# A decoder layer on one core: the first projections and the first attended head pair issued from one table of steps

**Profiler page.** How to read it: one execution, slowest core, us unless ns; L and a number is a source line. 1 busy time by engine, 2 the same in 40 slices (tenths; PEclk the granted TensorE clock), 3 DMA queues, 4 the chain that set the end, 5 groups by cost and what they waited for, 6 DMA issues and landing times. The chain is left out here.

```text
span 630.2 us, 14212 instructions
## 1 busy us (share of the span) xinstructions
PE 589.2 (93%) x4426; PEld 502.9 (80%) x4426; DVE 484.5 (77%) x1118; ACT 380.1 (60%) x1181; POOL 283.8 (45%) x325
## 2 busy tenths in 40 slices
PE   6797999999999999999999999886779999999997
PEld 5666888988988888888888888775558778877776
DVE  6974986986986986987887887668567877876765
ACT  4065557567567567567666575756675676667363
POOL 3462563763754664665565474455741111211000
PEclk9898999999999999999999999998799999999999
DMA  8100200200100110010020000600000000000000
GB/s 267 66 0 1 86 1 1 83 0 0 64 19 0 40 44 0 20 63 0 0 83 0 18 2 0 236 34 2 1 3 3 10 11 10 3 11 10 4 10 18
DMA packets 10316, 19.29 MB, mean 31 GB/s; under 512 B 2336, under 2 KB 5920, under 8 KB 10144
## 3 DMA queue, kind: packets, MB, share of 16 engines
q1 hardware_dynamic: 10272, 18.74, 8.7%
HBM read 17.55 MB, written 1.05 MB: 30 GB/s over the span
## 5 line engine op out<-in xcount | busy, mean ns | idle before, releaser
L799 POOL TENSOR_TENSOR sa_qe<-sa_ex,sa_enz 128x256 f32<-128x256 f32 x32 | 23.4, 730 | 84.9 <-ACT sa_ex L700 84.9
L726 ACT ACTIVATE sa_v<-bank 128x256 f32<-128x256 f32 x64 | 24.5, 383 | 60.2 <-PE bank L173 60.0
L171 PE MATMUL bank<-ht_hi,sa_qk_hi 128*128 128x512 f32 x128 | 55.6, 435 | 0.0
L171 PE MATMUL bank<-sa_vg_hi,ht_hi 128*128 128x512 f32 x128 | 52.8, 413 | 1.3 <-DVE sa_rope_sin L642 0.6
L793 POOL TENSOR_TENSOR sa_qt<-sa_rope_cos,sa_rope_sin 128x512 f32<-128x512 f32 x32 | 41.2, 1288 | 26.9 <-DVE sa_rope_sin L642 25.7
L700 ACT ACTIVATE sa_ex<-sa_okb,sa_minus_top 128x64 f32<-128x64 f32 x128 | 42.9, 339 | 15.1 <-DVE sa_minus_top L596 15.1
L640 DVE TENSOR_TENSOR sa_rope_cos<-bank,con 128x512 f32<-128x512 f32 x64 | 43.9, 685 | 9.7 <-PE bank L173 9.5
L173 PE MATMUL bank<-ht_hi,sa_qk_lo 128*128 128x512 f32 x128 | 51.0, 399 | 0.0
L172 PE MATMUL bank<-ht_lo,sa_qk_hi 128*128 128x512 f32 x128 | 50.7, 396 | 0.0
L173 PE MATMUL bank<-sa_vg_hi,ht_lo 128*128 128x512 f32 x128 | 50.6, 395 | 0.0
L172 PE MATMUL bank<-sa_vg_lo,ht_hi 128*128 128x512 f32 x128 | 50.5, 394 | 0.0
(11 more groups left out here) (210 smaller groups left out, 1875.5 us busy)
## 6 DMA issues: line engine op xcount, KB each, us to landing
sa_qk_raw<-in_wqk SPq DMA_DIRECT2D x8, 512.0 KB, 5.0
sa_vg_raw<-in_wvg SPq DMA_DIRECT2D x8, 512.0 KB, 3.3
sa_wo_raw<-in_wo SPq DMA_DIRECT2D x8, 256.0 KB, 3.6
xf_w_raw<-in_w SPq DMA_DIRECT2D x2, 640.0 KB, 10.2
xf_w_raw<-in_w SPq DMA_DIRECT2D x1, 1152.0 KB, 8.6
xs<-in_x SPq DMA_DIRECT2D x2, 512.0 KB, 4.6
hn<-in_w SPq DMA_DIRECT2D x2, 512.0 KB, 4.4
out<-xs SPq DMA_DIRECT2D x8, 128.0 KB, 1.7
```

The source lines that it names most:

```text
L171: pe.matmul(out, w_hi, m_hi, start=first, stop=False)
```

**Old kernel.**

| | us |
|---|---|
| median of 3 runs | 633.55 (632.15 to 635.58) |
| the profiled execution, its time | 632.11 |
| span of its profile | 630.2 |
| TensorE busy | 589.2 (93%) |
| VectorE busy | 484.5 (77%) |
| ScalarE busy | 380.1 (60%) |
| GpSimd busy | 283.8 (45%) |
| mean granted TensorE clock | 0.981 |

**Task.**

```python
# reference, cut
x = x + attn(layernorm(x))          # slot attention, below
x = x + xattn(layernorm(x), ctx, pos)   # axial rotary: cos/sin of pos * freqs
x = x + ffn(layernorm(x))           # 8 experts, top 2, and a shared one
...
q, k = rope(hs @ Wq.T), rope(hs @ Wk.T)            # per head      QK
v, g = hs @ Wv.T, hs @ Wg.T                        #               VG
s = clip(hs @ Ws1.T @ Ws2.T + bs2, -32, 32)        # [T, 64]       ST, SN
es = exp(s); enz = exp(-cumlogsumexp(s))           #               CS
A  = tril(q @ k.T * DK ** -0.5)                    #               A
qv = softmax(enz * (A @ es))                       #               E, T
W2 = tril((qv * enz) @ es.T)                       #               W
o  = W2 @ v                                        #               O
o_g = o * rsqrt(mean(o * o) + EPS) * g_norm * g * sigmoid(g)   #   OT
return o_g @ Wo.T                                  #               Y
```

**Patch.** The first projections and the turn that attends pair 0 (with the projections of pair 1) are taken out of the loop and issued from one table of steps per engine, (step, number, pair), with pair -1 for the first projections; the loop runs over pairs 1 to 5. In the table, steps of pair 0's attention stand among the first projections, and rounds of a table keep their banks by a plan. For round 0 each kind of projection (QK, ST, SN, VG, CS) has a semaphore of its own for filled and drained, so that the engines may take the kinds in different orders. The rotary steps are in the tables: angles (RA) first on VectorE, the sine (RS) on ScalarE after VG 2, the tables (RT) on VectorE ahead of QK 4. E now also waits for `es`, W for `es_t`. Some buffers are laid out in another order, and cross-attention's tables for its first turn and its last turns are written out in the order they had. Code for projections held back to the last pair (`LATE`) is there, with values (8) by which none is.

```diff
+LATE = {"VG": 8, "QK": 8}
+def apart(r, f):
+    return isinstance(r, int) and (r == 0 or r == PAIRS - 1 and is_late(f))
+def count_apart(r, f):
+    return f[1] + 1 - (LATE[f[0]] if r else 0)
+COUNTS = {"QK": 8, "ST": 2, "SN": 2, "VG": 8, "CS": 2}
+APART = [(0, step) for step in COUNTS] + [(PAIRS - 1, step) for step in LATE if LATE[step] < 8]
...
-DVE_FIRST = [("QK", 0), ("SN", 0), ("QK", 1), ("ST", 0), ("SN", 1), ("QK", 2), ("QK", 3), ("VG", 0), ("QK", 4),
-    ("VG", 1), ("QK", 5), ("VG", 2), ("QK", 6), ("VG", 3), ("ST", 1), ("VG", 4), ("VG", 5), ("QK", 7), ("VG", 6),
-    ("VG", 7)]
...
+H_PE = [("QK", 0, -1), ("QK", 1, -1), ("VG", 0, -1), ("QK", 2, -1), ("ST", 0, -1), ("QK", 3, -1), ("QK", 4, -1),
+    ("QK", 5, -1), ("VG", 1, -1), ("VG", 2, -1), ("SN", 0, -1), ("QK", 6, -1), ("QK", 7, -1), ("ST", 1, -1),
+    ("SN", 1, -1), ("VG", 3, -1), ("A", 0, 0), ("VG", 4, -1), ("VG", 5, -1), ("A", 1, 0), ("VG", 6, -1),
+    ("VG", 7, -1), ("E", 0, 0), ("CS", 0, -1), ("QK", 0, 0), ("E", 1, 0), ("A", 2, 0), ("SN", 0, 0), ("QK", 1, 0),
+    ("T", 0, 0), ("CS", 1, -1), ("E", 2, 0), ("A", 3, 0), ("T", 1, 0), ("ST", 0, 0), ("SN", 1, 0), ("W", 0, 0),
...
+H_DVE = [("RA", 0, -1), ("QK", 0, -1), ("QK", 1, -1), ("VG", 0, -1), ("QK", 2, -1), ("ST", 0, -1), ("QK", 3, -1),
+    ("VG", 1, -1), ("VG", 2, -1), ("SN", 0, -1), ("SN", 1, -1), ("RT", 0, -1), ("QK", 4, -1), ("A", 0, 0),
+    ("VG", 3, -1), ("ST", 1, -1), ("VG", 4, -1), ("QK", 5, -1), ("VG", 5, -1), ("QK", 6, -1), ("A", 1, 0),
+    ("VG", 6, -1), ("VG", 7, -1), ("QK", 7, -1), ("E", 0, 0), ("QK", 0, 0), ("E", 1, 0), ("SN", 0, 0), ("A", 2, 0),
...
+H_ACT = [("VG", 0, -1), ("W2P", 0, -1), ("VG", 1, -1), ("VG", 2, -1), ("RS", 0, -1), ("SN", 0, -1), ("VG", 3, -1),
+    ("SN", 1, -1), ("VG", 4, -1), ("QKHI", 0, -1), ("W2P", 0, 0), ("VG", 5, -1), ("ST", 0, -1), ("VG", 6, -1),
+    ("VG", 7, -1), ("CS", 0, -1), ("VGHI", 0, 0), ("E", 0, 0), ("E", 1, 0), ("T", 0, 0), ("SN", 0, 0), ("CS", 1, -1),
...
-def every_turn(engine, run, before_loop=lambda: None):
-    run(-1, attend=False, project=True, split_qk=True, split_vg=False)
-    before_loop()
-    with engine.Fori(0, PAIRS - 2) as i:
-        run(i, attend=True, project=True, split_qk=True, split_vg=True)
+FILLING = ("QK", "ST", "SN", "VG", "CS")
+ATTENDING = {("A", 0): (2,), ("E", 0): (3,), ("T", 0): (4,), ("W", 0): (5, 6), ("W", 1): (7,), ("O", 0): (6,), ("O", 1): (7,)}
+def head_plan():
+    plan, last = {}, dict.fromkeys(range(8))
+    for step, n, i in head_steps(H_PE):
+        if step in FILLING:
+            place = len(plan)
+            number = place % 8 if place < SPREAD else place % 2
+            plan[step, n, i] = number, last[number]
+            last[number] = (i + 1, (step, n))
+    return plan
+def every_turn(engine, head, run, banks, extra=(), before=lambda step, n, i: None):
+    plan = head_plan()
+    for step, n, i in head_steps(head):
+        before(step, n, i)
+        if step in dict(extra):
+            dict(extra)[step]()
+        else:
+            run(i, attend=i >= 0, project=True, split_qk=True, only=[(step, n)],
+                given=banks[plan[step, n, i][0]] if step in FILLING else None)
+    with engine.Fori(1, PAIRS - 2) as i:
+        run(i, attend=True, project=True, split_qk=True)
...
+    fill_apart = {(r, n): sem(f"fill{r}_{n}") for r, n in APART}
+    drain_apart = {(r, n): sem(f"drain{r}_{n}") for r, n in APART if n != "CS"}
+    def wait_filled(engine, r, f):
+        if apart(r, f):
+            engine.wait_ge(fill_apart[r, f[0]], count_apart(r, f))
+        else:
+            engine.wait_ge(fill, filled(r, f))
...
                 elif step == "E":
                     pe.wait_ge(masked, at(i, g))
+                    pe.wait_ge(es_done, 2 * i + g // 2 + 1)
...
                 elif step == "W":
                     pe.wait_ge(qet_done, at(i, g))
+                    pe.wait_ge(es_t_done, 2 * i + g // 2 + 1)
...
-        return every_turn(pe, run)
+        def head_waits(step, n, i):
+            if step in FILLING:
+                number, previous = plan[step, n, i]
+                if previous is not None:
+                    wait_drained(pe, *previous)
+                elif number in (4, 5):
+                    pe.wait_ge(u_full_done, number - 3)
+            for number in ATTENDING.get((step, n), ()):
+                wait_drained(pe, *last_fill(number))
+        return every_turn(pe, H_PE, run, banks, before=head_waits)
...
-        return every_turn(dve, run, before_loop=lambda: (rotary.vector_angles(dve), rotary.vector_tables(dve)))
+        return every_turn(dve, H_DVE, run, banks, {"RA": lambda: rotary.vector_angles(dve), "RT": lambda: rotary.vector_tables(dve)})
...
-        return every_turn(act, run, before_loop=lambda: rotary.scalar(act))
+        return every_turn(act, H_ACT, run, banks, {"RS": lambda: rotary.scalar(act)})
```

More of the change, by code:

```diff
@@ L84, in at, with is_late, place_of @@
     return 4 * i + g + 1 + LEAD
[L87 to L95, removed]
+LATE = {"VG": 8, "QK": 8}
+def is_late(f):
+    return f[1] >= LATE.get(f[0], 8)
+PLACE_LAST = {f: n for n, f in enumerate([f for f in FILLS if not is_late(f)])}
+def apart(r, f):
+    return isinstance(r, int) and (r == 0 or r == PAIRS - 1 and is_late(f))
+def place_of(r, f):
+    return PLACE_LAST[f] if isinstance(r, int) and r == PAIRS - 1 else PLACE[f]
 def filled(r, f):
-    return NFILL * r + PLACE[f] + 1
+    return NFILL * r + place_of(r, f) + 1
 def drained(r, f):
-    return NDRAIN * r + PLACE[f] + 1
+    return NDRAIN * r + place_of(r, f) + 1
+def count_apart(r, f):
+    return f[1] + 1 - (LATE[f[0]] if r else 0)
+COUNTS = {"QK": 8, "ST": 2, "SN": 2, "VG": 8, "CS": 2}
+APART = [(0, step) for step in COUNTS] + [(PAIRS - 1, step) for step in LATE if LATE[step] < 8]
 PE_ORDER = [("A", 0), ("QK", 0), ("E", 0), ("A", 1), ("SN", 0), ("E", 1), ("A", 2), ("T", 0), ("QK", 1), ("A", 3),
@@ L140, with turns @@
 PROJECTING = {"QK", "VG", "ST", "SN", "CS", "W2P", "VGHI", "VGLO", "QKHI", "QKLO"}
[L143 to L147, removed]
+def turns(order, i, split_qk):
+    for step, n in order:
+        if isinstance(i, int) and i == PAIRS - 2 and is_late((step, n)):
             continue
-        if (project if step in PROJECTING else attend):
+        if split_qk or step not in ("QKHI", "QKLO"):
@@ L150, in turns, with head_steps @@
             yield step, n
-def every_turn(engine, run, before_loop=lambda: None):
-    run(-1, attend=False, project=True, split_qk=True, split_vg=False)
-    before_loop()
-    with engine.Fori(0, PAIRS - 2) as i:
-        run(i, attend=True, project=True, split_qk=True, split_vg=True)
-    run(PAIRS - 2, attend=True, project=True, split_qk=False, split_vg=True)
-    def last_pair(step, n):
-        run(PAIRS - 1, attend=True, project=False, split_qk=False, split_vg=False, only=[(step, n)])
+def head_steps(order):
+    yield from order
@@ new lines, in last_fill, with last_pair @@
+def last_fill(number):
+    return [(i + 1, (step, n)) for (step, n, i), (bank_, _) in head_plan().items() if bank_ == number][-1]
+def every_turn(engine, head, run, banks, extra=(), before=lambda step, n, i: None):
[9 more added lines that the diff above has]
+        run(i, attend=True, project=True, split_qk=True)
+    run(PAIRS - 2, attend=True, project=True, split_qk=False)
+    def last_pair(step, n, ps=None):
+        if step in PROJECTING:
+            run(PAIRS - 2, attend=True, project=True, split_qk=False, only=[(step, n)], given=ps)
+        else:
+            run(PAIRS - 1, attend=True, project=False, split_qk=False, only=[(step, n)])
@@ L317, in slot_attention @@
     qk_hi, qk_lo = sb("qk_hi", [P, KC, 512], F32R), sb("qk_lo", [P, KC, 512], F32R)
-    vg_hi, vg_lo = sb("vg_hi", [P, KC, 512], F32R), sb("vg_lo", [P, KC, 512], F32R)
+    rope_cos, rope_sin = sb("rope_cos", [P, 2, HALF]), sb("rope_sin", [P, 2, HALF])
     ws1_raw, ws1_hi, ws1_lo = sb("ws1_raw", [P, KC, P]), sb("ws1_hi", [P, KC, P], F32R), sb("ws1_lo", [P, KC, P], F32R)
@@ L321, in slot_attention @@
     us = sb("us", [P, ALL], F32R)
-    rope_cos, rope_sin = sb("rope_cos", [P, 2, HALF]), sb("rope_sin", [P, 2, HALF])
-    th, st, sn = sb("th", [P, 2, 2 * DK]), sb("st", [P, 2, HALF]), sb("sn", [P, 2, HALF])
+    st, sn = sb("st", [P, 2, HALF]), sb("sn", [P, 2, HALF])
     es_hi, es_lo, tri_r = sb("es_hi", [P, 2, HALF], F32R), sb("es_lo", [P, 2, HALF], F32R), sb("tri_r", [P, TOK], F32R)
     log_cs = sb("log_cs", [P, 2, HALF])
+    places["late"] = nc.sbuf_base
+    vg_hi, vg_lo = sb("vg_hi", [P, KC, 512], F32R), sb("vg_lo", [P, KC, 512], F32R)
+    th = sb("th", [P, 2, 2 * DK])
     places["scores"] = nc.sbuf_base
@@ L360, in slot_attention, with wait_drained @@
     fill, drain, summed = sem("fill"), sem("drain"), sem("summed")
+    fill_apart = {(r, n): sem(f"fill{r}_{n}") for r, n in APART}
[3 more added lines that the diff above has]
+            engine.wait_ge(fill_apart[r, f[0]], count_apart(r, f))
+        else:
+            engine.wait_ge(fill, filled(r, f))
```

(137 more changed lines are left out.)

35 lines of the change are left out of this document (7 added, 28 removed), and 61 rows, old and new, of tables (H_ACT, H_DVE, H_PE, H_POOL).

**Predicted.** The prediction took TensorE, unfed from 16 to 70 us, to lose 8.67 us idle and at most 5.1 us of clock, together 13.8 us; about two thirds won back gives 633.55 - 9 = 624.5 us, range 619 to 630.5.

**Effect.** New time over old: 0.9898, so faster.

| | before | after |
|---|---|---|
| median, us | 632.61 (629.08 to 635.58, 6 runs) | 626.17 (624.78 to 627.46, 6 runs) |
| ratio, 95% interval | | 0.9898 (0.9875 to 0.992) |
| profiled execution, its time / span, us | 632.11 / 630.2 | 624.78 / 623.0 |
| TensorE busy; mean granted clock | 589.2 us; 0.981 | 583.9 us; 0.992 |

The account below looks back on a forecast made before the run.

Parts of the forecast that it names:

- From 16 to 70 us TensorE is not fed: Before the loop, TensorE idles 8.67 us, and the lowered clock costs at most 5.1 us more.
- the 9 of 13.8 us: From 16 to 70 us, about two thirds of idle time and lowered clock won back, since VectorE can hardly come earlier.
- The two waits that the prediction named: Before the loop: SN's 3.33 us for `us` filled by QK and VG; the first E's 3.14 us should vanish.
- leave the steady loop as it is: Loop turns after pair 0: no change in time, TensorE being 99% busy at clock 1.00 in a steady stretch.
- The way to the other side: Pair 0: held in-order queues cost four groups 3.14 us each, the clock about 5 us; 637.4 us, slower at 0.06.

**Why the prediction was right, and what it had not seen.**

- The direction and the time were right: forecast 624.5 us (9 us faster, range 619 to 630.5), measured 626.17, 6.4 us faster, a ratio of 0.9898 (0.9875 to 0.992). In the profiled executions (7.2 us) the gain is two terms of opposite sign, and 0.5 us of rest: about 11.4 us won up to the end of pair 0, and about 4.7 us lost in the loop. The forecast had 9 for the first and nothing for the second, so that it came this close partly by luck.

- "From 16 to 70 us TensorE is not fed: 8.67 us idle, at most 5.1 us of lowered clock" held, and more of it came back than the 9 of 13.8 us that the prediction took. Up to the end of pair 0, idle time fell from 8.67 to 2.36 us and the mean granted clock rose from 0.94 to 1.00, worth 5.3 us; pair 0 ended at 92.41 us instead of 103.84. The prediction took only two thirds because VectorE, busy 13.45 of 14 us in 16:30, could hardly come earlier there. VectorE is as busy there after the change (13.51 us), but TensorE is busy for all 14.00 us instead of 10.67: in the new order it has work there that does not need VectorE's `us`.

- Main cause of the win: steps of pair 0 among the first projections. With every step of the first projections put back ahead of pair 0, order, semaphores and rotary steps as changed, pair 0 ended at 103.15 us and the kernel took 635.5 us (1.0043, 1.002 to 1.0066). So with this order 103.15 - 92.41 = 10.7 of the 11.4 us hang on the interleaving. That does not show that no other order could win them without it: in this run TensorE waited 4.40 us for GpSimd ahead of CS 1, which this order leaves late.

- The two waits that the prediction named (3.33 us of SN for the operand `us` that VectorE makes, 3.14 us of E behind the sine) did vanish, but taking them away is not by itself worth their time. With only the rotary steps moved in the old kernel, and the loop's table load put by hand at the turn's start, where it was, E's wait fell to 0.23 us, and yet the kernel took 632.05 us (0.9988, 0.9965 to 1.0011): VectorE, already behind, did the angles and tables earlier, TensorE waited 3.85 us for a bank at 45.4 us, and the clock fell there. In the run without interleaving SN waits no more either, and TensorE waits 4.40 us ahead of CS 1. In both runs the time taken away came back further on; in the kernel after, where TensorE had pair 0's steps to do meanwhile, it did not.

- The step that failed is "leave the steady loop as it is". Its turns grew from 48.38 to 49.23 us. ScalarE loads two function tables in a turn, one for the logarithm at its end and one for Tanh, and each load takes 1.28 us. Before, the second load stood at the turn's start, in slack; after, in front of Tanh of VG 0, from where it delays the exp of group 3, so that TensorE waits 0.64 us for `qe`. With the load put back at the turn's start the turn takes 48.42 us and the kernel 621.45 us (0.9834, 0.9794 to 0.9873).

- Why the load moved: before, the sine was ScalarE's last work with a table ahead of the loop, so that the table at the turn's start was the sine's on entering and the logarithm's on coming round; after, it is the logarithm's in both cases. Each load belongs to one line of the program, the same in every turn of the loop (L686 before, L845 after), so that one place must serve both ways into the turn: the sine's table needs a load there at once, while the logarithm's serves until Tanh. That is a reading of the traces, and two things support it. With only the rotary steps moved in the old kernel, the load moved too, the turns took 49.28 us and the kernel 638.42 us (1.010, 1.006 to 1.0139). And in the old kernel itself the turn of pair 6, which stands outside the loop and follows the logarithm only, had its load in front of Tanh. The Trainium skill's page "ScalarE: Activation LUTs" (What ACT_TABLE_LOAD costs) gives about 1283 ns for a load, with which the trace's 1.28 us agrees, and about 1380 ns of drain on top, which the trace does not show: from the end of the copy (210.54 + 0.38) to Tanh (212.24) it is 1.32 us in all.

- The suspicion that the two new waits of TensorE in E and W cost something fell: without them in the loop the turns stayed at 49.23 us and the kernel took 626.91 us (0.9903, 0.9875 to 0.9932).

- The way to the other side (each group of pair 0 costs a wait of 3.14 us and the clock falls) did not come: the longest wait of an E of pair 0 is 0.77 us, and the granted clock is 1.00 from 16 us to the end of pair 0. The mask of A 0 starts at 37.55 us instead of 54.61, among the projections.

- Open: how the 10.7 us of interleaving divide among its single steps, and what an order of the first projections that is made to run alone would reach. Neither was tried.

**What to carry to other kernels.**

Moving a step out of the way of a loop can change the loop itself, through state that is carried into it: look for which function table ScalarE holds on entering and on coming round, and set it by hand where a load is free (here one line, 4.7 us between the medians of 626.17 and 621.45). Before a wait is counted as gain, ask which engine is the limit behind it; here one run removed a wait of over 3 us and another run two of them, and neither kernel became faster until TensorE had other work in that stretch. Compare one steady turn of both traces, from the same step on: a shift that starts at one instruction points to its cause, here a load of 1.28 us.

**What the runs showed that was not expected.**

An engine's work ahead of a loop cost 0.85 us in each turn of it, by moving a load of 1.28 us. And the lowered clock followed the long waits of TensorE, wherever they lay. A granted clock of 1.00 is the upper of its two levels, 2.4 GHz, and 0.57 means that most of the stretch ran at the lower, 1.2 GHz. The granted clock was 0.57 in 56:64 before (after the wait of 3.14 us), 0.57 in 44:52 with the rotary steps alone moved and the load put back (after 3.85 us), 0.79 in 44:52 with the rotary steps alone moved (after 2.09 us), 0.57 in 50:60 without interleaving (after 4.40 us), and 1.00 from 16 us to the end of pair 0 in the kernel after, whose longest wait of TensorE in that stretch is 0.77 us.
